# Group maxima and reciprocals of the FP4 packing in a PSUM bank, one bank for the transposed x

### Which function is being tuned?

```python
x = x + attention(layernorm(x), ctx, ctx, mask, Wq, bq, Wk, bk, Wv, bv, Wo, bo)   # 16 heads of 64
x = x + ffn(layernorm(x), w_gate, w_up, w_down)                                    # hidden size 1408

def fp4_quant_dequant(x):                        # groups of 16 along the last dimension
    xb = x.reshape(shape[:-1] + (shape[-1] // 16, 16))
    scale = max(max(abs(xb)) / 6.0, 1e-12)
    xn = xb / scale
    q = GRID[searchsorted(MID, abs(xn))] * sign(xn) * scale
ffn: h = silu(fp4(x) @ fp4(w_gate).T) * (fp4(x) @ fp4(w_up).T);  fp4(h) @ fp4(w_down).T
```

### Which lines change?

The two SBUF tiles of the packing in project, peak and inv, are replaced by one PSUM tile with three planes: 0 for the group maxima, 1 for the reciprocals, 2 for the shrunk reciprocals. The scale of a piece stays in SBUF. PSUM has eight banks; six are the outputs' ring, and the transposed x keeps one bank (TB = 1) in place of two. On TensorE the transposition of tile t waits for the low part of tile t - TB.

```diff
--- before.py
+++ after.py
@@ -190,7 +190,7 @@
         wraw = m.sb("wraw", [P, DK, HALF])
         bias = {n: m.sb(f"b{n}", [P, FEATS // P]) for n in "kq"}
         xt = [m.sb(f"xt_{part}", [P, DK, SEQ], F32R) for part in ("hi", "lo")]
-        ST, OB, TB = 4, 6, 2
+        ST, OB, TB = 4, 6, 1
         stage = [m.sb(f"stage{i}", [P, 2 * BANK], F32R) for i in range(ST)]
         stats = m.sb("stats", [P, XT, 6])
         mean_var = m.sb("mean_var", [P, XT, 2])
@@ -199,10 +199,9 @@
         ident = m.sb("ident", [P, P])
         a = [m.sb(f"a{i}", [P, WIDE]) for i in range(A_RING)]
         magic = [m.sb(f"magic{i}", [P, WIDE]) for i in range(MAGIC_RING)]
-        peak = m.sb("peak", [P, WIDE // GROUP])
-        inv = m.sb("inv", [P, WIDE // GROUP])
         obank = [m.ps(f"obank{i}", [P, BANK]) for i in range(OB)]
         tbank = [m.ps(f"tbank{i}", [P, BANK]) for i in range(TB)]
+        peak = m.ps("peak", [P, 3, WIDE // GROUP])
 
         consts, padded, b_loaded, x_loaded = (m.sem(n) for n in ("consts", "padded", "b_loaded", "x_loaded"))
         ctx_loaded = [m.sem(f"ctx_loaded{i}") for i in range(2)]
@@ -455,16 +454,16 @@
                 if i or k:
                     dve.wait_ge(quant_step, STEPS * i + k)
                 if k == 0:
-                    ins = nc.vector.tensor_reduce(peak[:, 0:g], blocks, AX.X, ALU.max, apply_absolute_value=True)
+                    ins = nc.vector.tensor_reduce(peak[:, 0, 0:g], blocks, AX.X, ALU.max, apply_absolute_value=True)
                 elif k == 1:
-                    ins = nc.vector.tensor_scalar(scale, peak[:, 0:g], 1.0 / FP4_MAX, SCALE_MIN, ALU.mult, ALU.max)
+                    ins = nc.vector.tensor_scalar(scale, peak[:, 0, 0:g], 1.0 / FP4_MAX, SCALE_MIN, ALU.mult, ALU.max)
                 elif k == 2:
-                    ins = nc.vector.reciprocal(inv[:, 0:g], scale)
+                    ins = nc.vector.reciprocal(peak[:, 1, 0:g], scale)
                 elif k == 3:
-                    ins = nc.vector.tensor_scalar(peak[:, 0:g], inv[:, 0:g], SHRINK, None, ALU.mult)
+                    ins = nc.vector.tensor_scalar(peak[:, 2, 0:g], peak[:, 1, 0:g], SHRINK, None, ALU.mult)
                 elif k == 4:
                     ins = nc.vector.tensor_tensor(blocks, blocks,
-                                                  peak[:, 0:g].unsqueeze(2).to_broadcast([P, g, GROUP]), ALU.mult)
+                                                  peak[:, 2, 0:g].unsqueeze(2).to_broadcast([P, g, GROUP]), ALU.mult)
                 elif k == 5:
                     if i >= MAGIC_RING:
                         dve.wait_ge(packed_done, i - MAGIC_RING + 1)
```

### Where does the old version spend its time?

How to read it: one execution, slowest core, us unless ns; L and a number is a source line. 1 busy time by engine, 2 the same in 40 slices (tenths; PEclk the granted TensorE clock), 3 DMA queues, 4 the chain that set the end, 5 groups by cost and what they waited for, 6 DMA issues and landing times. The chain is left out here.

```text
span 751.7 us, 9451 instructions; the slowest of 8 cores (742.2 to 751.7 us)
## 1 busy us (share of the span) xinstructions
PE 668.1 (89%) x3212; PEld 536.7 (71%) x3212; DVE 586.7 (78%) x1013; ACT 350.2 (47%) x632; POOL 216.0 (29%) x206
## 2 busy tenths in 40 slices
PE   4889798979936999999999999999998866799997
PEld 4788676867813677777777777777776655689996
DVE  2499899999856988888888888888855388977665
ACT  3333122232311677777777677777785322223221
POOL 1027566725360000000000000000001652776652
PEclk9999899999975999999999999999998997899999
DMA  8877977676669956676555555566032000000001
GB/s 226 227 207 199 285 239 241 267 255 234 224 172 210 161 119 140 139 140 140 121 116 121 114 124 117 127 139 140 2 113 70 1 0 1 0 1 1 1 1 57
DMA packets 63315, 97.61 MB, mean 130 GB/s; under 512 B 5921, under 2 KB 42914, under 8 KB 63266
## 3 DMA queue, kind: packets, MB, share of 16 engines
q1 hardware_dynamic: 61042, 88.34, 46.5%
q0 software_dynamic: 2224, 8.65, 4.1%
HBM read 64.92 MB, written 32.00 MB: 129 GB/s over the span
## 5 line engine op out<-in xcount | busy, mean ns | idle before, releaser
L794 ACT ACTIVATE att_p_hi<-att_s_bank 128x512 fp32r<-128x512 f32 x208 | 124.2, 597 | 113.5 <-PE att_s_bank L710 112.5
L836 DVE TENSOR_REDUCE att_pmax<-att_c_bank 128x1 f32<-128x512 f32 x192 | 131.1, 687 | 28.2 <-PE att_c_bank L749 24.1
L827 DVE TENSOR_TENSOR att_p_lo<-att_s_bank,att_p_hi 128x512 fp32r<-128x512 f32 x208 | 141.9, 682 | 12.4 <-ACT att_s_bank L796 11.9
L796 ACT ACTIVATE att_s_bank<-att_s_bank 128x512 f32<-128x512 f32 x208 | 124.0, 596 | 0.0
L641 POOL TENSOR_TENSOR kept_o_all<-kept_o_all,att_bv_all 128x256 f32<-128x256 f32 x16 | 11.7, 734 | 337.8 <-DVE kept_o_all L848 337.8
L749 PE MATMUL att_c_bank<-att_key_b,att_query_c 128*128 128x512 f32 x192 | 80.0, 424 | 14.3 <-DMA att_query_c<-dram_q_parts 11.8
L709 PE MATMUL att_s_bank<-att_query_a,att_key_a 128*128 128x512 f32 x208 | 86.4, 415 | 5.7 <-DMA att_query_b<-att_nmax_rows 4.9
L710 PE MATMUL att_s_bank<-att_query_b,att_key_b 128*128 128x512 f32 x208 | 82.6, 397 | 0.0
L729 PE MATMUL att_l_bank<-att_p_lo,att_val 128*66 128x512 f32 x208 | 82.1, 395 | 0.0
L728 PE MATMUL att_l_bank<-att_p_hi,att_sum_only 128*66 128x512 f32 x208 | 82.1, 395 | 0.0
L720 PE MATMUL att_o_bank<-att_p_hi,att_val 128*128 128x512 f32 x208 | 81.8, 393 | 0.0
(11 more groups left out here) (212 smaller groups left out, 1490.5 us busy)
## 6 DMA issues: line engine op xcount, KB each, us to landing
dram_v_parts<-proj_stage SPq DMA_DIRECT2D x26, 512.0 KB, 3.6
att_val<-dram_v_parts SPq DMA_DIRECT2D x16, 832.0 KB, 8.8
att_key_a<-dram_k_parts SPq DMA_DIRECT2D x32, 400.5 KB, 7.3
dram_k_parts<-proj_stage SPq DMA_DIRECT2D x24, 400.0 KB, 5.4
att_key_b<-dram_k_parts SPq DMA_DIRECT2D x16, 400.5 KB, 4.7
proj_a<-in_w_gate_up POOLq DMA_DIRECT2D x11, 512.0 KB, 7.2
dram_q_parts<-proj_stage SPq DMA_DIRECT2D x8, 512.0 KB, 2.8
att_query_a<-dram_q_parts SPq DMA_DIRECT2D x32, 128.0 KB, 7.2
```

What stands on the lines that cost most here:

```text
L794: nc.scalar.activation(p_hi[e % HI_RING][:], s_bank[e % S_RING][:], ACT.Exp, scale=DH ** -0.5).then_inc(hi_made, 1)
L796: nc.scalar.activation(s_bank[e % S_RING][:], s_bank[e % S_RING][:], ACT.Exp, scale=DH ** -0.5).then_inc(exped, 1)
L827: nc.vector.tensor_tensor(p_lo[e % LO_RING][:], s_bank[e % S_RING][:], p_hi[e % HI_RING][:].bitcast(F32), ALU.subtract).then_inc(lo_made, 1)
L836: nc.vector.tensor_reduce(pmax[:, qt, c:c + 1], bank[:], AX.X, ALU.max).then_inc(c_freed, 1)
```

### How fast was the old version?

| | before |
|---|---|
| time, median of 3 runs (lowest to highest) | 754.15 us (753.41 to 761.55) |
| profiled execution: its own time / span of its slowest core | 753.66 us / 751.7 us |
| spans of the eight cores | 742.2 to 751.7 us |
| PE matmul busy | 668.1 us (89%) |
| DVE (VectorE) busy | 586.7 us (78%) |
| ACT (ScalarE) busy | 350.2 us (47%) |
| POOL (GpSimd) busy | 216.0 us (29%) |

### What did the forecast say?

VectorE was taken to hold the kernel early on, TensorE's waits of 15.2 us bounding the gain. Output banks 7 plus normalised x 3.5 minus single bank 1.5 made 9 us: 745 us, range 738 to 753.

### Did it help?

The edit saved 0.65% of the run time.

| | before | after |
|---|---|---|
| time, median of 20 runs each | 753.41 us | 748.59 us |
| ratio after to before, 95% interval | | 0.9935 (0.9913 to 0.9956) |
| start of the last k matmul, mean of the eight cores | 98.2 us | 97.3 us |
| from there to the last v matmul, mean of the eight cores | 85.0 us | 81.2 us |
| start of the last q matmul, mean of the eight cores | 205.2 us | 200.5 us |

The kernel is faster by 0.65%, about 4.8 us. The stage of the change accounts for it: its last matmuls of q (those of the two high parts, read on each core) start 4.7 us sooner. In some executions, of most of the kernels here, a few cores or one die get a lower granted clock and the time is longer (in the profiled execution after, cores 4 and 5 had 0.84 from 500 to 740 us, where cores 2 and 3 had 0.94); the ratios here leave out the executions that were slow by it, the medians do not.

The account below looks back on a forecast made before the run.

Parts of the forecast that it names:

- The likeliest case named: Whole kernel: faster by over 1%, given a chance of 0.57.
- the case within 1%: Whole kernel: time within 1% of before, given a chance of 0.36.
- The mechanism: Packing steps L460 and L464: VectorE waits for GpSimd's SBUF work; PSUM operands give best times, relieving VectorE of 22.8 us.
- The multiply by the shrunk reciprocals: Packing on VectorE: the broadcast multiply should cost what it did before.
- The step that failed first: TensorE's waits for output banks (L491): 7 of 10.7 us expected to go, the k stores holding back the rest.
- the last third: Output-bank waits: the part of 10.7 us beyond the 7 counted as gain, kept back by stores of k.
- The second term mis-sized: One bank for the transposed x: turns 2 to 4 each wait 0.5 us for VectorE's subtraction, a 1.5 us loss.
- The term for the normalised x: TensorE's wait before the first transposition: 3.5 of 4.5 us expected to go.
- the prediction's own sum: Whole kernel: 7 us from output banks plus 3.5 from normalised x minus 1.5 for the single bank, 9 us gained.
- The way to a slower kernel: Small steps stay slow with PSUM operands, three turns each wait about 3 us: 763 us; slower given 0.07.

### Why was the prediction right in direction and range and wrong in size?

The change is faster, 748.59 us, inside the predicted 738 to 753, but by 4.8 us where 9 were forecast. The likeliest case named, faster by over 1%, did not come: the gain is 0.65%, which falls to the case within 1%, given 0.36.

- **The mechanism was right.** The prediction read the spread of the small packing steps (176 to 1,872 ns for 64 numbers a partition) as VectorE waiting for GpSimd's work in SBUF, and expected their best times with PSUM operands. After the change they take 194 to 232 ns, and VectorE is relieved of 26.4 us on core 1, where 22.8 had been worked out. With both tiles left in SBUF and GpSimd's addition and subtraction cut to 16 columns the steps fell to 175 to 198 ns as well. In the trace before, every slow step of core 1 ends within 0.06 us of the end of GpSimd's instruction. The Trainium skill, "SBUF — State Buffer", section "Who interferes with whom", states that VectorE and GpSimd share a pair of SBUF ports under an exclusive lock, that a tensor_scalar can enter the mode that takes it, and that the later one is blocked until the other's instruction ends. The trace agrees (61.16 us against 61.12). "VectorE: DVE Perf Modes" of the Trainium skill, section "Why PSUM operands drop a tier", adds that a PSUM operand keeps an instruction out of that mode. The 0.21 and 0.22 us of two such steps inside a running instruction of GpSimd agree.
- **The multiply by the shrunk reciprocals was rightly left at its cost.** It reads its broadcast operand from PSUM now and takes 1,217 ns, 1,219 before.
- **The step that failed first is the k part.** The prediction expected 7 of the 10.7 us that TensorE waited there for output banks to go. The last k matmul starts 0.9 us sooner, and the wait is 7.8 us, 8.8 before (means of the eight cores; on core 1, where the 10.7 was read, it is 9.0). The prediction named the limit, the stores of k, and gave it too little: it took the wait as VectorE's and the stores as a cap on the last third. Before the change there were two limits of almost the same height. With most of the loads of packed weights left out, the changed kernel's k part ended 7.4 us sooner and the kernel before's 1.5 us. Relieving VectorE alone moves it by 0.9 us, less traffic alone by 1.5, both by 8.3; only the last is clear of the spread between the cores. The sign stood in the trace before: from 60 to 80 us the DMA share was 0.78, and on core 1 ScalarE waited 52.7 us for stores of k; it waits 52.7 us still.
- **The second term mis-sized is the single bank.** Forecast were three waits of 0.5 us, 1.5 us. With the single bank put alone into the kernel before, the v part was 5.2 us longer and the kernel 0.82% slower (760.56 us against 753.68). In the changed kernel only one of the three turns waits, but for 1.5 to 4.0 us, because VectorE comes to the first low part late: on core 1 it ends the normalisation at 160.4 us, then clears three queued outputs between steps of the packing, and takes the low part at 165.7. So on all eight cores the second turn starts 7.4 us after the first; with two banks given back it was 3.2 us on core 1. And where the gap is long it is paid twice. On core 7, which waits 4.0 us, the granted clock is 0.50 from 160 to 165 us, that is 1.2 GHz, and the third turn starts 5.8 us after the second; on core 1, which waits 1.5 us, the clock is 1.00 behind the gap (165 to 170 us), 2.4 GHz, and the third turn starts 3.2 us after the second. With two banks given back (and five for the outputs) the v part took 73.9 us in place of 81.2 and the kernel 744.00 us.
- **The term for the normalised x was right in the mean of the cores**: 3.5 us were expected to go, and the wait fell from 5.5 to 1.8 us. On core 1, where the prediction had read 4.5 us, it fell only to 3.8.
- **Part of the hit in the range is luck.** With the k part at its 0.9 us, the normalised x at 3.7 and the single bank at 5.2, the prediction's own sum comes to a loss of 0.6 us. The measured gain of 4.8 needs terms that it left out: a wait of 2.5 us for an output of v, which went as well, and probably matmuls that run at the higher clock where a wait has become shorter, which no run priced by itself.
- **The way to a slower kernel that the prediction gave did not come.** It needed small steps that stay slow with PSUM operands, and they got fast. Its other half, turns that wait about 3 us, came for one turn of three.

The main cause of the measured outcome: freeing VectorE of its waits for GpSimd is worth about 10 us in the v part (85.0 to 75.1 us with GpSimd's work cut, 73.9 us with the packing's tiles in PSUM, two banks for the transposed x in both), and 5 to 7 of these are given back by the bank that the change takes from the transposed x (81.2 us in the changed kernel; 5.2 us more where that bank alone was taken from the kernel before). The k part adds 0.9 us, as the volume that the DMA queues move holds it.

### What carries over to other kernels?

A tiny VectorE instruction whose minimum is 0.18 us and whose maximum is 1.9 us is waiting, not working: lay its end against the ends of GpSimd's instructions, and if they agree, try a PSUM operand, which freed it here. A bank taken for that isn't free: ask which handover loses its second buffer, and price the gap with the matmuls that may run slower behind it. And where the engine in front and the stores behind are both near their limit, as VectorE at 19.66 of 20 us and the DMA engines at 0.78 here, relieving one of them alone can gain little: 0.9 or 1.5 us here, 8.3 for both.

### What did the runs show that was not expected?

Which instructions wait is not a matter of SBUF alone: in the kernel before, the reciprocal of the same 64 numbers in SBUF took 533 to 554 ns whether GpSimd ran or not, while the two tensor_scalars beside it spread over a factor of ten. Part of the waiting only moved: the step that takes the exponent, which stays in SBUF, now sometimes starts while GpSimd still works, and takes 13.3 us in all on core 1, 11.8 before. And two more staging tiles raised the landing of a k store from 6.8 to 11.5 us while k ended only 3.0 us sooner in the mean.
